# One of 24 row gathers becomes a one-hot product on TensorE, and a step's sums move to the front of its order

**Trace summary.** One profiled execution on the slowest core, in us unless ns is written; L12 is line 12 of the kernel. 1 busy time (PEld: TensorE's weight loads), 2 busy tenths in 40 slices (PEclk: granted clock), 3 DMA queues, 4 the chain that ended last, 5 costly groups with the idle time before them and its releaser, 6 DMA issues. The chain is left out here.

```text
span 9104.4 us, 149747 instructions
## 1 busy us (share of the span) xinstructions
PE 4448.0 (49%) x36620; PEld 3469.7 (38%) x36620; DVE 4399.3 (48%) x15732; ACT 1118.8 (12%) x4722; POOL 4726.7 (52%) x5116
## 2 busy tenths in 40 slices
PE   8964444444444455444444444445444444444444
PEld 5653333333333344333333333334333333333333
DVE  5554444444444454444444444444444444444445
ACT  3221111111111111111111111111111111111111
POOL 1225555555555544555555555554555555555554
PEclk9965555555555555555555555555555555555555
DMA  4532222222222222222222222222222222222222
GB/s 135 159 98 69 69 70 69 70 70 69 70 70 70 70 65 76 70 69 71 71 69 70 70 71 69 71 70 73 67 69 71 70 69 70 68 71 70 70 69 62
DMA packets 687682, 675.79 MB, mean 74 GB/s; under 512 B 369234, under 2 KB 506388, under 8 KB 687636
## 3 DMA queue, kind: packets, MB, share of 16 engines
q0 software_dynamic: 161600, 320.52, 14.0%
q1 hardware_dynamic: 496944, 301.76, 12.6%
q10 hardware_dynamic: 29092, 52.97, 1.9%
HBM read 652.96 MB, written 21.67 MB: 74 GB/s over the span
## 5 line engine op out<-in xcount | busy, mean ns | idle before, releaser
L1621 POOL DMA_INDIRECT Gall<-KV,sdn x4848 | 4590.1, 947 | 3767.5 <-issue 1386.8
L955 PE MATMUL pM<-Mb,OTs 42*128 42x6 bf16 (+1 forms) x4800 | 211.3, 163 | 3270.1 <-DVE df L825 3205.4
L955 PEld LDWEIGHTS pM<-Mb,OTs 42*128 42x128 bf16 x4800 | 176.4, 102 | 3635.5 <-issue 3635.5
L963 PE MATMUL pG<-O,vals 128*66 128x42 f32 (+1 forms) x10736 | 1297.9, 307 | 46.9 <-issue 45.6
L963 PEld LDWEIGHTS pG<-O,vals 128*66 128x66 f32 (+1 forms) x10736 | 1203.0, 222 | 75.6 <-issue 37.4
L722 DVE SCALAR_TENSOR_TENSOR O<-sdn,bf,pM 128x336 f32<-128x336 int32 x603 | 338.6, 561 | 1842.9 <-remote 1466.3
L896 PE MATMUL pE<-bd,ea 128*128 128x256 f32 x1212 | 744.5, 712 | 23.1 <-PEq L1242 13.3
L811 DVE TENSOR_REDUCE X<-pY 42x18 f32<-42x54 f32 (+1 forms) x600 | 115.6, 193 | 1297.3 <-remote 1275.4
L901 PE MATMUL pE<-bd,ea 128*128 128x256 f32 x1212 | 649.0, 633 | 18.0 <-issue 16.4
L765 DVE TENSOR_TENSOR kj<-kj,pQ 128x512 f32<-128x512 f32 x603 | 410.1, 680 | 459.9 <-PE pY L948 233.0
L994 ACT ACTIVATE vals<-dd 128x16 f32<-128x16 f32 (+1 forms) x606 | 131.6, 217 | 3715.2 <-DVE dd L834 1866.0
(11 more groups left out here) (223 smaller groups left out, 6595.8 us busy)
## 6 DMA issues: line engine op xcount, KB each, us to landing
db<-D SPq DMA_DIRECT2D x606, 256.0 KB
ea<-in_ea SPq DMA_DIRECT2D x606, 128.0 KB
Gall<-KV,sdn POOLq DMA_INDIRECT x4848
db<-D ACTq DMA_DIRECT2D x202, 256.0 KB, 3.5
qw<-QT SPq DMA_DIRECT2D x1818, 5.2 KB
dr<-in_dr SPq DMA_DIRECT2D x1212, 4.0 KB
ea<-in_ea SPq DMA_DIRECT2D x202, 64.0 KB, 3.4
sdn<-in_sdn SPq DMA_DIRECT2D x606, 12.0 KB
```

Source lines behind the costliest of these rows:

```text
L955: return e.matmul(pme[:, j, :], OTs[u][0:W, j, :], Mb[:, 0:3 * H], start=True, stop=True)
L963: return e.matmul(out[0:AR, 0:W], vals[u][:, j, 0:AR], O[u][:, j, :], start=j == 0, stop=j == T - 1)
L1621: e.indirect_dma_start(G[u][:, j, :], None, kvtab, bass.IndirectOffsetOnAxis(ap=sdn[u][:, j:j + 1], axis=0)).then_inc(s_g[u], 16)
```

**Old kernel.**

- median of 3 runs: 9101.79 us
- profiled execution: 9106.26 us, span 9104.4 us
- busy: PE, DVE, POOL, ACT: 4448.0, 4399.3, 4726.7, 1118.8 us
- granted TensorE clock, mean of the span: 0.528

**Reference program.**

```python
kj = k[src] + e                       # e = edge_attr @ We
alpha = sum(q[dst] * kj, -1) / sqrt(C)
m = segment_max(alpha, dst)
a = exp(alpha - m[dst])
a = a / (segment_sum(a, dst) + 1e-16)
vj = v[src] + e
out = segment_sum(a * vj, dst) + x @ Ws + bs
```

**Patch.** The table `k|v` is also kept in SBUF (`KVS`, 50 tiles of 128 rows). The source numbers of each block's eighth tile are collected in the mean pass and stored as keys. In one of the three loop slots GpSimd makes seven gathers. For the eighth tile VectorE compares the keys with row numbers to make 13 one-hot matrices (4, 4 and 5 in three successive steps, `v_oh`), TensorE multiplies each with four tiles of the table into `pG` (`p_gp`), and VectorE picks the right quarter of the 512 columns by a mask (`v_sel`). The sums move from `pG` to another PSUM tile (`pSumS`) and to the head of TensorE's step.

```diff
-                "V": ["A kj", "A vj", ... "A flag", "A O", "B X", ...
+                "V": ["A sel", "A kj", "A vj", ... "A flag", "A O", "Z oh", "B X", ...
-                "P": ["B Fb", "A q", "D agg7", "B Mn", "Z e", "A aT", "B Me"],
+                "P": ["D agg7", "B Fb", "A q", "A gp", "B Mn", "Z e", "A aT", "B Me"],
...
-        sums = [pG, pG, pG] if att else [pG, pQ, pY]
+        sums = [pSumS, pSumS, pSumS] if att else [pG, pQ, pY]
...
+        def v_sel(e, s, inc, n):
+            u = s.slot
+            to = G[u][:, LAST, :]
+            e.tensor_scalar(quarter[:, :], sdn[u][:, LAST:T], 7, 3, ALU.logical_shift_right,
+                            ALU.bitwise_and).then_inc(sel_V, 1)
+            e.wait_ge(sel_V, sel_at(s, 0))
+            e.tensor_tensor(msk[:, :], ioq[:, :], quarter[:, :].to_broadcast([128, 4]),
+                            ALU.is_equal).then_inc(sel_V, 1)
+            e.wait_ge(sel_V, sel_at(s, 1))
+            after(e, "P", "gp", s - 1)
+            e.tensor_scalar(to, pPick[:, 0, :], msk[:, 0:1], None, ALU.mult).then_inc(sel_V, 1)
+            for k in range(1, 4):
+                e.wait_ge(sel_V, sel_at(s, k + 1))
+                i = e.scalar_tensor_tensor(to, pPick[:, k, :], msk[:, k:k + 1], to, ALU.mult, ALU.add)
...
+        def v_oh(e, s):
+            k = (s.slot - pick_slot) % 3
+            m, f = PIECE[k], FROM[k]
...
+            return e.scalar_tensor_tensor(
+                oh[s.slot][:, 0:m, :], kb[:, :].unsqueeze(1).to_broadcast([128, m, 128]), prow[:, 0:1],
+                pQd[:, f:f + m].unsqueeze(2).to_broadcast([128, m, 128]), ALU.subtract, ALU.is_equal)
...
+        def p_gp(e, s):
+            k = (s.slot - pick_slot) % 3
+            after(e, "V", "oh", s)
...
+            for n in range(PIECE[k]):
+                q = order_q[FROM[k] + n]
+                m = min(4, NT - 4 * q)
+                p = e.matmul(pG[:, 0:128 * m], oh[s.slot][:, n, :],
+                             KVS[:, 4 * q:4 * q + m, :].rearrange("p t c -> p (t c)"),
+                             start=k == 0 and n == 0, stop=k == 2 and n == PIECE[k] - 1)
...
+            if "D" in on:
+                after(e, "V", "scan", bt)
+                hold(e)
+                p_fac(e, dt, pFacS)
+                for j in range(T - 1):
+                    p_agg(e, dt, j)
+                p_agg(e, dt, T - 1).then_inc(pP, 1)
...
-            for j in range(T):
+            for j in range(T - 1 if picks(s) else T):
```

More of the change, by code:

```diff
@@ L21 @@
 SL = 4
+LAST = T - 1
 class Sizes:
@@ L32, in __init__ @@
         self.idle = n + 1
+        self.quads = -(-self.tiles // 4)
         self.peel = (self.blocks - 4) % 3 + 1
@@ L69, in build @@
     N = z.n
+    QUADS = z.quads
+    order_q = list(range(QUADS - 2)) + [QUADS - 1, QUADS - 2]
+    PIECE = [QUADS // 3, QUADS // 3, QUADS - 2 * (QUADS // 3)]
+    FROM = [0, PIECE[0], PIECE[0] + PIECE[1]]
+    KG = -(-SM // 4)
     def sb(name, shape, dt=F32):
@@ L82, in build @@
     WK = sb("WK", [128, NT, 64])
+    KVS = sb("KVS", [128, NT, 128])
     hT = sb("hT", [65, NCOL])
@@ L97, in build @@
     f0 = sb("f0", [128, 1])
-    ioi = sb("ioi", [128, SM], I32)
-    iof = sb("iof", [128, SM])
     bf = sb("bf", [128, SM])
@@ L105, in build, with scratch @@
     ntr = sb("ntr", [128, 1], I32)
[L106 to L110, removed]
     pcol = sb("pcol", [128, 2, 2])
-    cmp_ = sb("cmp_", [128, 2, SM])
-    dlh = sb("dlh", [128, 2, 128])
     ones = sb("ones", [128, 128])
-    n3 = sb("n3", [1, 2, SM])
-    stg = sb("stg", [128, SL, 4, 192])
+    stg = sb("stg", [128, SL, 4, 64])
     stq = sb("stq", [128, SL, 4, 192], BF16)
-    rq = sb("rq", [128, SL, 4, 64])
+    rq = sb("rq", [128, 2, 4, 64])
+    spare_cols = [0]
+    def scratch(parts, a, b, dt=F32):
+        c0 = spare_cols[0]
+        spare_cols[0] += a * b
+        v = KVS[0:parts, :, :].rearrange("p t c -> p (t c)")[:, c0:c0 + a * b]
+        v = v if dt is F32 else v.bitcast(dt)
+        return v.rearrange("p (a b) -> p a b", a=a)
+    fl, flf = scratch(1, 2, B, I32), scratch(1, 2, B)
+    wi, wf = scratch(1, 2, B, I32), scratch(1, 4, B)
+    pe_, n3 = scratch(1, 4, B + 1), scratch(1, 2, SM)
+    cmp_, dlh = scratch(128, 2, SM), scratch(128, 2, 128)
+    ioi, iof = scratch(128, 1, SM, I32)[:, 0, :], scratch(128, 1, SM)[:, 0, :]
     Gall = sb("Gall", [128, 3 * T * 128])
@@ L123, in build @@
     dnarrow = Gall[:, B * T:B * T + B * T // 2].bitcast(I16)
+    srcT = sb("srcT", [128, 4 * KG])
+    kb = sb("kb", [128, 128], I16)
+    oh = [sb(f"oh{u}", [128, PIECE[2], 128]) for u in range(3)]
+    quarter = sb("quarter", [128, 1], I32)
+    msk = sb("msk", [128, 4])
+    prow = sb("prow", [128, 1])
+    ioW = sb("ioW", [128, W])
+    ioq = sb("ioq", [128, 4], I32)
     sdn = [sb(f"sdn{u}", [128, 3 * T], I32) for u in range(3)]
@@ L164, in build @@
     pIo = pM[:, 6 * T:6 * T + W]
+    pQd = pM[:, 6 * T + W:6 * T + W + QUADS]
+    pPick = pG[:, :].rearrange("p (i c) -> p i c", i=4)
+    pSumS = pS[:, 256:256 + W]
     pFac = pG[0:66, 64:65]
@@ L172, in build @@
     D16 = dram("D16", [B, BE], I16)
+    K16 = dram("K16", [4 * KG, 128], I16)
     KV = [dram(f"KV{l}", [NCOL, 128]) for l in range(3)]
@@ L188, in build @@
     s_o = sem("out_landed")
+    s_kn = sem("keys_stored")
+    key_P, key_V = sem("keys_P"), sem("keys_V")
     su_V, su_P, su_G, su_A = sem("setup_V"), sem("setup_P"), sem("setup_G"), sem("setup_A")
@@ L195, in build @@
                  "base", "base1", "over", "base2", "tbase", "tblock", "n0", "n1", "n2", "ntr", "me0", "onb",
-                 "cb", "cbh0", "cbh1", "rowf", "rowf4", "row1", "row2", "row12", "rowin", "thirds", "below", "third", "rowbase", "narrow", "iop"] + [f"qz{u}" for u in range(3)]
+                 "cb", "cbh0", "cbh1", "rowf", "rowf4", "row1", "row2", "row12", "rowin", "thirds", "below", "third", "rowbase", "narrow", "iop", "quads", "quads1", "quads2", "prow", "srcT", "ioW", "ioq"] + [f"qz{u}" for u in range(3)]
                 + [f"flg{u}" for u in range(3)] + [f"one{u}" for u in range(3)])
@@ L337, in vector_setup @@
         e.tensor_copy(pIo, iof[:, 0:W]).then_inc(su_V, 1)
+        for k, q in enumerate(order_q):
+            if k == q and k:
+                continue
+            m = QUADS - 2 if k == 0 else 1
+            e.tensor_scalar(pQd[:, k:k + m], iof[:, q:q + m], 128.0, None, ALU.mult).then_inc(su_V, 1)
+        e.tensor_copy(prow[:, :], pmi[:, :]).then_inc(su_V, 1)
+        e.memset(srcT[:, :], 0.0).then_inc(su_V, 1)
+        e.tensor_copy(ioW[:, :], iof[:, 0:W]).then_inc(su_V, 1)
+        e.tensor_copy(ioq[:, :], ioi[:, 0:4]).then_inc(su_V, 1)
         for u in range(3):
@@ L359, in tensor_setup, with sync_keys, tensor_keys, vector_keys @@
                      start=k == 0, stop=k == 1).then_inc(su_P, 1)
+    key_i = kj[0:KG, :, :].rearrange("p j c -> p (j c)").bitcast(I32)
+    key_hi = vj[0][0:KG, :, :].rearrange("p j c -> p (j c)").bitcast(I32)
+    key_lo = vj[1][0:KG, :, :].rearrange("p j c -> p (j c)").bitcast(I32)
+    key_n = vj[2][0:KG, 0:4, :].rearrange("p j c -> p (j c)").bitcast(I16)
+    def sync_keys(e):
+        e.wait_ge(key_V, 4)
+        e.dma_start(K16.rearrange("(g r) m -> r g m", g=4),
+                    key_n.rearrange("p (g m) -> p g m", g=4)).then_inc(s_kn, 16)
+    def tensor_keys(e, ready):
+        for sm, v in ready:
+            e.wait_ge(sm, v)
+        for g in range(4):
+            p = e.transpose(pQ[0:KG, 128 * g:128 * g + 128], srcT[:, KG * g:KG * g + KG], ident[:, :])
+        p.then_inc(key_P, 1)
+    def vector_keys(e):
+        e.wait_ge(key_P, 1)
+        e.tensor_copy(key_i, pQ[0:KG, :]).then_inc(key_V, 1)
+        e.wait_ge(key_V, 1)
+        e.tensor_scalar(key_hi, key_i, 9, 7, ALU.logical_shift_right, ALU.logical_shift_left).then_inc(key_V, 1)
+        e.tensor_scalar(key_lo, key_i, 127, None, ALU.bitwise_and).then_inc(key_V, 1)
+        e.wait_ge(key_V, 3)
+        e.tensor_tensor(key_n, key_hi, key_lo, ALU.add).then_inc(key_V, 1)
     NG = -(-NT // 4)
@@ L377, in node_phase @@
         kv_landed, qt_landed = list(kv_stored), list(qt_stored)
-        before_kv, before_qt = {}, {}
+        before_qt = {}
         for c in range(NG if tables else 0):
@@ L382, in node_phase @@
             if kv is not None:
-                before_kv[c] = kv_landed[c % SL]
                 kv_landed[c % SL] += 16
@@ L538, in rows_A @@
         def rows_A(e, c):
-            g, m = c % SL, tiles_of[c]
-            if before_kv[c]:
-                e.wait_ge(s_kv[g], before_kv[c])
+            m = tiles_of[c]
             e.wait_ge(own["P"], pP["mm", c])
-            e.activation(stg[:, g, 0:m, 0:128], kv_bank[c % 2][:, 0:128 * m].rearrange("p (t c) -> p t c", t=m),
+            e.activation(KVS[:, cells(c), :], kv_bank[c % 2][:, 0:128 * m].rearrange("p (t c) -> p t c", t=m),
                          ACT.Copy).then_inc(own["A"], 1)
@@ L551, in query_A @@
             e.wait_ge(own["P"], pP["qs", c])
```

(147 more changed lines are left out.)

**Outcome.** Slower: a run takes 3.6% more time than it did.

The changed kernel takes 9422.0 us (median of 9 runs, 9385.74 to 9468.35) against 9093.67 us before (10 runs): 1.036 times, 95% interval 1.0338 to 1.0382, so 328 us slower. The forecast was 9900 us.

The account below looks back on a forecast made before the run. The prediction took VectorE to set the pace, with TensorE staying near it: 9102 us before, plus 850 us of new VectorE work, minus 50 us for TensorE's shorter products, gave 9900 us, range 8840 to 10750.

Parts of the forecast that it names:

- 850 us of new VectorE work: Attention passes, VectorE: one-hots (about 0.93 us a step) plus selection operations (0.5 us a step) add about 850 us over 600 steps.
- Gathered rows lie ready, so little of this is on the path: GpSimd: some 200 of 4848 gathers go, 250 us, little of it gained, since kj waited only 48.7 us.
- 250 us of GpSimd time: GpSimd in the attention passes: some 200 gathers removed, at about 1.25 us each with a gap.
- I do not expect the stops to absorb new work: VectorE's stops ahead of O (1842.9 us) and X (1297.3 us), 5.2 us a step, would not take in new work.
- one-hots: VectorE: each step gains one one-hot over 512 or 640 columns, about 0.93 us.
- selection: VectorE: every third step gains six selection operations at about 0.25 us each, 0.5 us a step.
- The prediction's rival: VectorE's unseen stops, tied to gathers or absorbing new work as the clock rises, let the shorter GpSimd queue show: 8850 us; faster 0.27.
- TensorE's products: 12.5 float32 products in three steps, up to 11.5 us a step; TensorE stays near VectorE's new pace as its clock partly recovers.

**Why the prediction was right in its direction and wrong in its size.**

**The main cause was not in the sum.** The forecast said "slower", but for another reason than the one that made it so; the direction was luck. It put 850 us of new VectorE work wholly on the path, and gave nothing, without a reason, to the sums' move to the front of TensorE's step. That move (with the new PSUM tile, their place in TensorE's output memory, that goes with it; no run parts the two), with all gathers and without the product, took 9451.34 us against 9090.8 us: 361 us, more than the 328 us of the whole change. Before, the transpose of the scan was first in TensorE's step, and VectorE's masked copies followed at once (346.1 us of waiting in the span). Now eight sums, 2.03 us together, stand in front of it, and VectorE waits there: 1538.1 us, 2008.5 us with the order alone.

**"Gathered rows lie ready, so little of this is on the path" was the wrong step.** It was read from kj, the consumer, which waited 48.7 us in all. The rows did lie ready. But leaving the eighth gather out of every third step of the old kernel, with nothing in its place, saved 320 us, more than the 250 us of GpSimd time that had been reckoned for them. Gathers were on the path through VectorE's stops, which mostly last until a step's row of gathers is over, and through the load of the source numbers: loaded early, the old kernel took 8823.41 us against 9156.17 us.

**"I do not expect the stops to absorb new work" was the step that made the sum too large.** The prediction took the stops for a cost of VectorE's own instruction stream. They are waits for TensorE: of the 1031 stops of over 1 us ahead of operations that wait for TensorE's semaphore (4076 us), 937 (3809 us) end within 0.06 us of a count of that semaphore, and nearly all of those counts (914) come more than 0.2 us after any counted product's recorded end. The size of the new VectorE work was right in total (844 us against 850), by parts that missed in opposite directions: one-hots 471 us against some 560, selection 347 against 300. Its place on the path was not. With one-hots cut to 128 columns VectorE had 264 us less to do and the kernel was as slow as the change (1.0383 against 1.036 times): what was taken from the work came back as waiting. VectorE's four long stops (ahead of O, X, fw and the product with q) take 3502 us in the change against 4322 us with the new order alone: they soaked up 820 us. One-hots, products and selection together cost some 80 us (below), not 850. The prediction's rival, stops tied to the gathers that soak up new work while the clock rises, had the mechanism; its 8850 us did not come, as it too left out the new order.

**TensorE's products were rightly taken to stay near the pace.** At 0.73 of the clock instead of 0.50 they took 3289.6 us, 5.4 us a step, not up to 11.5 us (by the prediction's own terms 11.7); making one product a step instead of four or five gave about 40 us, with the clock back at 0.53.

**The balance.** The new order costs 4.0%; in it, leaving out the eighth gather of every third step returns 1.3% (3.5% in the old order); the one-hots, products and selection in its place cost 0.9%. That makes the 3.6%: in us 361, less near 120, plus near 80.

**By what means the order costs.** VectorE's wait for the transposed scan now falls into the row of gathers. While a row lasts, the semaphore by which TensorE counts its finished products mostly rises late, often only when the row is over (2332 of 2860 recorded counts in the old kernel), and VectorE waits for it. Two runs of the new order alone show this from both sides. With source numbers loaded early, and so gathers that can start earlier, it took 10049.61 us (1.098 times the old kernel on its chip), the masked copy, in the step looked at, starting 1.83 us after a row's last gather, 7.6 us after the transpose it needs. With a row that starts only after VectorE has passed that copy, so with later gathers, it took 8773.02 us (0.965 times); place and tile of the sums are the same in both, so what costs is how they meet with the row of gathers. A theory in which gathers matter only by how early they start fails at both. The same later start in the whole change cost 7% more (10074.96 us), as VectorE then stopped at X and at the sums' addition instead; so how much of the loss the one wait explains in the changed kernel itself is not shown.

**What to carry to other kernels.**

A consumer that never waits for its data does not prove the producer off the path: leave some of the producer's work out, with nothing in its place, and time it. Before an order is changed, ask of each operation that moves back who waits for it, and during whose work that wait will fall; here 2 us of sums in front of one transpose cost 361 us. When a stop's releaser is "remote", compare its end with the ends of the other engines' work, step by step, and with the times at which the awaited semaphore itself rose: here they told a late count of TensorE from a slow VectorE.

**What the runs showed of the hardware.**

GpSimd's rows of gathers and TensorE's counts are tied. In the mean pass of the old kernel, which has no gathers, all 616 recorded counts of TensorE's semaphore came within 0.2 us of a counted product's recorded end. In its attention passes, of the 2860 counts between the first gather of a row and 2.1 us after its last, 2332 came later than that, 1773 of them after the last gather. In the same stretches none of over 4200 recorded counts of VectorE and over 1000 of ScalarE was late. VectorE then starts 0.02 to 0.04 us after TensorE's count in the steps shown.

The stops follow. Between 4400 and 4700 us the old kernel has 39 VectorE stops of over 1 us, 148.7 us in all; 147.3 us lie between the first gather of a row and 1.8 us after its last, a time that makes up some 84% of the stretch, and 20 of the stops end 1.5 to 2.1 us after a row. In the new order with early numbers 14 of 21 do. Others end when a single gather does, as at 4506.81 us above, and some with neither (X at 4516.92 us in the change with the late row, 0.4 us after the maxima and 0.02 us after their count). The stops begin where VectorE waits on TensorE's semaphore.

Why TensorE's counts come late is open, and so is whether only the counts do or the products too, as the recorded ends of products are modelled. In the new order with early numbers three counts rise within 0.13 us for products whose recorded ends lie 0.75 us apart. The Trainium skill, GPSIMD Engine Reference, section "Key points", says that GpSimd shares its SBUF interfaces with VectorE and contends with VectorE instructions in a 2-port mode or with two SBUF inputs. The trace does not fit that alone: X, held 5.87 us before 4507.12 us in the old kernel, reads only PSUM (42x54), fw has one input in SBUF, and both started with TensorE's count. A gather itself was steady in all kernels, 0.944 to 0.955 us with 0.30 us behind it.
